# Maximum chunks one further ahead, last projection a unit apart, deviation chain behind the GELU, first transfers reordered

**Profile.** How to read it: one execution, slowest core, us unless ns; L and a number is a source line. 1 busy time by engine, 2 the same in 40 slices (tenths; PEclk the granted TensorE clock), 3 DMA queues, 4 the chain that set the end, 5 groups by cost and what they waited for, 6 DMA issues and landing times.

```text
span 1901.8 us, 81213 instructions
## 1 busy us (share of the span) xinstructions
PE 1731.2 (91%) x36352; PEld 1101.8 (58%) x36352; DVE 1304.8 (69%) x2256; ACT 1186.8 (62%) x2162; POOL 489.8 (26%) x599
## 2 busy tenths in 40 slices
PE   6589988989989998999989999899998999999996
PEld 4155555555655655656556566656655565765663
DVE  5567776857758676777748677586775867677752
ACT  1066665767657675666746667566764766666783
POOL 2131112303413043221523114131342304311040
PEclk8689999999999999999999999999999999999998
DMA  7546327343363425454363542626336351434200
GB/s 253 112 125 161 97 76 140 82 121 102 97 126 98 125 81 101 122 132 117 88 108 91 139 109 78 136 68 153 98 93 128 82 140 53 112 92 107 64 4 12
DMA packets 162914, 200.91 MB, mean 106 GB/s; under 512 B 44046, under 2 KB 120238, under 8 KB 162310
## 3 DMA queue, kind: packets, MB, share of 16 engines
q1 hardware_dynamic: 161205, 191.30, 41.1%
q10 hardware_dynamic: 1168, 4.22, 0.6%
q0 software_dynamic: 192, 0.20, 0.0%
HBM read 147.44 MB, written 48.20 MB: 103 GB/s over the span
## 4 chain that ended last, share of the span: by engine, by line
PE 62%; DVE 13%; SPq 6%; POOL 5%; issue 5%; DMA 5%; ACT 2%; another core or an unknown queue 0%; POOLq 0%; ACTq 0%
PE p_misc L1318 21%; PE p_sc L1318 13%; PE p_acc L1371 13%; PE p_mx L1318 13%; DVE maxes L1053 8%; SPq L559 2%; SPq L489 2%; DMA scr_k<-parts 2%; POOL parts L735 2%; DVE rest L1143 2%; POOL g_t L759 1%; DMA scr_ones<-max_parts 1%; POOL z L756 1%; DMA scr_max<-max_rows 1%; POOL parts L733 1%
## 5 line engine op out<-in xcount | busy, mean ns | idle before, releaser
L936 ACT ACTIVATE prob<-p_sc 128x512 f32<-128x512 f32 (+1 forms) x1664 | 960.4, 598 | 509.4 <-PE p_sc L1318 477.4
L1053 DVE TENSOR_REDUCE maxes<-p_mx 128x1 f32<-128x802 f32 x1024 | 985.6, 984 | 408.1 <-PE p_mx L1318 391.7
L1318 PE MATMUL p_sc<-qst,kst 100*32 100x256 bf16 x13056 | 728.4, 276 | 18.9 <-DMA qst<-scr_max 14.1
L1318 PE MATMUL p_mx<-kst,qst 97*32 97x401 bf16 x8192 | 587.9, 342 | 49.4 <-DVE maxes L1053 29.7
L1318 PEld LDWEIGHTS p_sc<-qst,kst 100*32 100x32 bf16 x13056 | 416.7, 98 | 283.0 <-ACT prob L936 39.7
L1371 PE MATMUL p_acc<-prob,vals 128*17 128x256 f32 x6656 | 561.6, 384 | 4.8 <-issue 4.5
L1371 PEld LDWEIGHTS p_acc<-prob,vals 128*17 128x17 f32 x6656 | 214.6, 98 | 185.6 <-issue 68.0
L1318 PEld LDWEIGHTS p_mx<-kst,qst 97*32 97x32 bf16 x8192 | 249.3, 97 | 98.1 <-DVE maxes L1053 68.3
L735 POOL TENSOR_TENSOR parts<-rest,parts 128x512 bf16<-128x512 f32 (+1 forms) x139 | 136.1, 980 | 234.9 <-DVE parts L1145 219.1
L768 POOL TENSOR_TENSOR o_pair<-o_tr,o_rec 128x128 f32<-128x128 f32 x64 | 25.7, 402 | 453.9 <-DVE o_rec L1082 453.3
L1318 PE MATMUL p_misc<-ctxt,w 128*32 128x512 f32 (+1 forms) x1056 | 116.3, 518 | 9.2 <-DVE max_rows L1131 6.2
(11 more groups left out here) (137 smaller groups left out, 1023.2 us busy)
## 6 DMA issues: line engine op xcount, KB each, us to landing
kst<-scr_k SPq DMA_DIRECT2D x384, 200.1 KB
scr_k<-parts SPq DMA_DIRECT2D x94, 384.0 KB, 3.7
ctxt<-in_ctx_turned_dram SPq DMA_DIRECT2D x36, 384.0 KB, 5.2
ctxn<-in_ctx_dram SPq DMA_DIRECT2D x32, 384.0 KB
qst<-scr_q SPq DMA_DIRECT2D x378, 32.0 KB, 2.9
ctxn<-in_ctx_turned_dram SPq DMA_DIRECT2D x28, 384.0 KB
scr_q<-parts SPq DMA_DIRECT2D x15, 384.0 KB, 2.9
g_t<-scr_rstd SPq DMA_DIRECT2D x7, 800.5 KB, 4.9
```

The source lines that it names most:

```text
L936: act.activation(prob[0:rows, u % 2, 2 * half:2 * half + 2, :].rearrange("p h t -> p (h t)"), p_sc[0:rows, half, :], ACT.Exp).then_inc(exp ...
L1053: dve.tensor_reduce(maxes[:, c:c + 1], p_mx[:, c % 2, :, 0:CW], AX.XY, ALU.max).then_inc(chunk_done, 1)
L1318: ins = mm(into[r0:r1, :], weights[:, r0:r1], moving, start=start, stop=stop)
```

**Old kernel.**

| what | value |
|---|---|
| median of 3 runs | 1903.46 us (1900.06 to 1905.67) |
| profiled execution, own time | 1903.59 us |
| span of the profile | 1901.8 us |
| TensorE busy | 1731.2 us (91%), granted clock 0.961 |
| VectorE busy | 1304.8 us (69%) |
| ScalarE busy | 1186.8 us (62%) |
| GpSimd busy | 489.8 us (26%) |
| first score matmul of block 0 | at 99.3 us |

**Task.**

```python
# layer 0: layer norm of the context, no norm of the queries
a = layer_norm(ctx, ln_gamma, ln_beta)
Q, K, V = heads(x @ Wq.T), heads(a @ Wk.T), heads(a @ Wv.T)
x = x + tanh(gate) * (softmax(mask(Q @ K.T / 4)) @ V) @ Wo.T
# layer 1: layer norm of the queries, plain context, MLP behind
q, k, v = heads(layer_norm(x) @ q_w + q_b), heads(ctx @ k_w + k_b), heads(ctx @ v_w + v_b)
hidden = softmax(q @ k.T / 4) @ v @ cproj_w + cproj_b + x
out = hidden + gelu(layer_norm(hidden) @ fc_w + fc_b) @ proj_w + proj_b
```

**Modification.** Four things are changed.

- `EARLY` goes from 6 to 7: one chunk more is made before block 0, and from then on each chunk comes one place earlier. Three entries of the second list of `DOUBLES` move by a unit. `MAXIMA_AT` stays as it was, so that the last chunk of the group turned at unit 8 is made at unit 6 and no longer at unit 7.
- The second half of the last projection (`PJ`, 1) runs at units 44 to 46, no longer at 43 to 45, in the blocks that have it.
- The chain that makes the context's reciprocal deviation moves: the variance from unit 37 to 39 (VectorE), the root from 38 to 41 (GpSimd), its store from 40 to 43, its spread from 47 to 48. GpSimd's last GELU step is at unit 38.
- Ahead of block 0, the first transfer of `x_turned` goes to ScalarE's queue; the store of the ones goes ahead of the context's loads, its placing behind the store of the queries; other weights and biases (`load_the_rest`, `w1`, `wfc`, `wpj`), the second context load and the scaled context's loads come later.

```diff
@@ chunks and pieces
-           {1, 3, 8, 13, 16, 21, 27, 30, 34, 37, 40, 49})
-EARLY = 6
+           {1, 3, 8, 12, 16, 21, 26, 29, 34, 37, 40, 49})
+EARLY = 7
...
-        ... **tiles_at("PJ", 42, 45)},
+        ... **tiles_at("PJ", 42, 46)},
...
-RSTD_OUT_AT = 40
-RSTD_IN_AT = 47
+VAR_AT = 39
+ROOT_AT = 41
+RSTD_OUT_AT = 43
+RSTD_IN_AT = 48
@@ sync queue, ahead of block 0
-            sp.dma_start(y[:, :, :], x_turned[0]).then_inc(xt_in, 16)
-            sp.wait_ge(const_made, 1)
+            sp.wait_ge(const_made, 2)
+            sp.dma_start(scr_ones, early_ones[:, :, :].rearrange("p k a -> p (k a)")).then_inc(ones_out, 16)
             for k in range(CTX_PARTS + 1):
                 ctx_load(sp, 0, k)
             for k in range(CTX_PARTS + 1):
                 js = turned_part(k)
                 sp.dma_start(ctxt[:, js, :, :], ctx_turned[0, :, js, :, :]).then_inc(turned_in, 16)
-            with nc.allow_non_contiguous_dma(reason="rows of ones, once"):
+            def load_the_rest():
                 sp.dma_start(xin[0][:, :, :], x[0].rearrange("(p t) d -> p t d", t=TT)).then_inc(x_in, 16)
-                sp.wait_ge(const_made, 2)
-                sp.dma_start(scr_ones, early_ones[:, :, :].rearrange("p k a -> p (k a)")).then_inc(ones_out, 16)
+                sp.dma_start(wo[:, :, :, :], w_out).then_inc(loaded, 16)
...
+            def place_ones():
                 sp.wait_ge(ones_out, 16)
...
-            sp.wait_ge(mask_made, 1)
-            sp.dma_start(scr_mask, mask_h).then_inc(mask_stored, 16)
-            sp.wait_ge(mask_stored, 16)
+            def store_mask():
+                sp.wait_ge(mask_made, 1)
+                sp.dma_start(scr_mask, mask_h).then_inc(mask_stored, 16)
...
+                    if first and piece == ("K", 0, 0):
+                        hold(sp, mask_stored, 16)
...
                     if blk.n0 < 0 and kind == "Q":
+                        place_ones()
+                        store_mask()
+                    if blk.n0 < 0 and piece == ("K", 0, 0):
+                        load_the_rest()
+                    if blk.n0 < 0 and piece == ("K", 0, 2):
                         hold(sp, ctx_stats, 1)
                         for k in range(CTX_PARTS + 1):
                             ctx_load(sp, 1, k)
...
                         store_rstd(1)
-                        for k in range(CTX_PARTS + 1):
-                            load_scaled(1, k)
                     if blk.n0 < 0 and piece == ("MX", NG):
                         hold(sp, parts_out[0], 16 * blk.uses_through(8, 0))
                         spread_rstd(1)
+                        for k in range(CTX_PARTS + 1):
+                            load_scaled(1, k)
@@ GpSimd
-                    if loads_ctx(blk) and u == max(STATS_AT) + 2:
+                    if loads_ctx(blk) and u == ROOT_AT:
                         inverse_root(mv[:, :, 1], rstd[:, :], next_prep_b(blk), ctx_var, ctx_eps, ctx_rstd)
@@ ScalarE
+            act.dma_start(y[:, :, :], x_turned[0]).then_inc(xt_in, 16)
...
-            act.dma_start(wo[:, :, :, :], w_out).then_inc(loaded, 16)
-            act.dma_start(w1[:, :, :, :], wqkv1).then_inc(loaded, 16)
-            act.dma_start(wfc[:, :, :], w_fc).then_inc(loaded, 16)
-            act.dma_start(wpj[:, :, :], w_pj).then_inc(loaded, 16)
...
+                    if blk.n0 < 0 and piece == ("K", 0, 1):
+                        act.dma_start(w1[:, :, :, :], wqkv1).then_inc(loaded, 16)
+                        act.dma_start(wfc[:, :, :], w_fc).then_inc(loaded, 16)
+                        act.dma_start(wpj[:, :, :], w_pj).then_inc(loaded, 16)
@@ VectorE
-                    if loads_ctx(blk) and u == max(STATS_AT) + 1:
+                    if loads_ctx(blk) and u == VAR_AT:
                         ctx_var_all(next_prep_b(blk))
```

More of the change, by code:

```diff
@@ L55 @@
 DOUBLES = ({1, 3, 11, 14, 18, 24, 27, 31, 37, 40, 43, 51},
-           {1, 3, 8, 13, 16, 21, 27, 30, 34, 37, 40, 49})
-EARLY = 6
+           {1, 3, 8, 12, 16, 21, 26, 29, 34, 37, 40, 49})
+EARLY = 7
 for doubles in DOUBLES:
-    assert all(sum(n - 5 <= u < n + 8 for u in doubles) == 3 for n in (13, 26, 39))
-    assert sum(u < 8 for u in doubles) == 2 and sum(u >= 47 for u in doubles) == EARLY - 5
+    assert all(sum(n - 6 <= u < n + 7 for u in doubles) == 3 for n in (13, 26, 39))
+    assert sum(u < 7 for u in doubles) == 2 and sum(u >= 46 for u in doubles) == 1
 MAXIMA_AT = {8: ("MX", 1), 21: ("MX", 2), 34: ("MX", 3), 47: ("MX", 4)}
@@ L84 @@
     3: {4: ("XT",), 5: ("WO", 0), 6: ("WO", 1), 11: ("HT",), 16: ("Q",), **k_at(1, 3, 10, 14, 18, 23, 25, 28),
-        **tiles_at("FC", 13, 20, 27, 33), **tiles_at("V", 7, 30, 36, 38, 49, 51, 31), **tiles_at("PJ", 42, 45)},
+        **tiles_at("FC", 13, 20, 27, 33), **tiles_at("V", 7, 30, 36, 38, 49, 51, 31), **tiles_at("PJ", 42, 46)},
     14: {5: ("WO", 0), 7: ("WO", 1), 17: ("XT",), 20: ("Q",), **k_at(11, 13, 15, 16, 23, 26, 29, 30),
          **tiles_at("V", 33, 36, 39, 42, 45, 49, 50)},
-    15: {5: ("WO", 0), 6: ("WO", 1), 11: ("HT",), **tiles_at("FC", 13, 20, 27, 33), **tiles_at("PJ", 42, 45)},
+    15: {5: ("WO", 0), 6: ("WO", 1), 11: ("HT",), **tiles_at("FC", 13, 20, 27, 33), **tiles_at("PJ", 42, 46)},
     16: dict(enumerate([("WO", 0), ("WO", 1), ("HT",), ("FC", 0), ("FC", 1), ("FC", 2), ("FC", 3),
@@ L505, in _ @@
                 sp.dma_start(ctxt[:, js, :, :], ctx_turned[0, :, js, :, :]).then_inc(turned_in, 16)
-            with nc.allow_non_contiguous_dma(reason="rows of ones, once"):
+            def load_the_rest():
                 sp.dma_start(xin[0][:, :, :], x[0].rearrange("(p t) d -> p t d", t=TT)).then_inc(x_in, 16)
-                sp.wait_ge(const_made, 2)
-                sp.dma_start(scr_ones, early_ones[:, :, :].rearrange("p k a -> p (k a)")).then_inc(ones_out, 16)
+                sp.dma_start(wo[:, :, :, :], w_out).then_inc(loaded, 16)
+                sp.dma_start(pj_bias[:, :], pj_b.unsqueeze(0).broadcast_to([P, D])).then_inc(loaded, 16)
+                sp.dma_start(tgate, gate.unsqueeze(0).broadcast_to([P, 1])).then_inc(loaded, 16)
+                sp.dma_start(hid[:, 0, :], o_b.unsqueeze(0).broadcast_to([P, D])).then_inc(loaded, 16)
+            def place_ones():
                 sp.wait_ge(ones_out, 16)
@@ L516, in _ @@
                              ).then_inc(ones_in, 16)
-            sp.dma_start(pj_bias[:, :], pj_b.unsqueeze(0).broadcast_to([P, D])).then_inc(loaded, 16)
-            sp.dma_start(tgate, gate.unsqueeze(0).broadcast_to([P, 1])).then_inc(loaded, 16)
-            sp.dma_start(hid[:, 0, :], o_b.unsqueeze(0).broadcast_to([P, D])).then_inc(loaded, 16)
-            sp.wait_ge(mask_made, 1)
-            sp.dma_start(scr_mask, mask_h).then_inc(mask_stored, 16)
-            sp.wait_ge(mask_stored, 16)
+            def store_mask():
+                sp.wait_ge(mask_made, 1)
+                sp.dma_start(scr_mask, mask_h).then_inc(mask_stored, 16)
             def split_out(blk, piece):
```

**Outcome.** The kernel now needs 2.6% less time.

The kernel after took 1852.58 us (median of four runs, 1847.09 to 1860.86) against 1903.05 us of the kernel before: a ratio of 0.9739, with a 95% interval of 0.9700 to 0.9778. That is 50 us, 2.6%.

A forecast was written before the change was run, and what follows sets the result against it. TensorE was taken to bound the blocks (busy 91%), transfers the stretch before block 0; 31 us in the blocks plus 5 and 3 us ahead made 39, from 1903 to 1864, stated as 1868 us, 8 in 10 between 1848 and 1888.

The forecast's parts named there:

- TensorE's waits in the blocks: In the blocks: three waits shrink, at the turn 20 us, the copy 4 us, the GELU 7 us; together 31 us.
- Ahead of block 0: Before block 0, where transfers bind: 3 us from the store of the ones and 5 us from the last maxima.
- The last step: Whole kernel: the summed 1864 us was raised to 1868 us, as removed waits seldom come back whole.
- the 20 us that the forecast had for the turn: Blocks, turn of the maxima: with VectorE's split made a unit earlier, 20 of the 25.7 us of waits go.
- The copy of the turned rows: Blocks, piece behind the turn: its 13.1 us wait, still behind the same unit's reductions, falls by 4 us.
- the chunks' own waits for reductions: Blocks: the 25.3 us of chunks waiting for reductions were left as they are.
- The GELU: Blocks, last projection: of 9.1 us waiting for the GELU, which stood behind the root on GpSimd, 7 us go.
- the store of the ones: Ahead of block 0: it took 17.25 us behind the context's loads; freeing it counts 3 us net.
- The counter-term: Ahead of block 0: weights taken off the start return beside the fetch of the keys, about 2.8 MB, 7 us.
- the maxima: Ahead of block 0: the last maxima took 12.64 us to get out behind the scaled context; 5 us gained.
- The strongest way to a slower time: Chunk waits take back the blocks' 31 us and late loads delay the first keys by 13 us: 1916 us; slower 0.04.

**Why the prediction came out right, and which of its terms were off.**

The forecast was 1868 us with a range of 1848 to 1888; 1852.6 us lies inside, 15 us under the likeliest value. TensorE's waits in the blocks were named rightly as what the change removes. For them 31 us were forecast, and the blocks gave 53.6 us in the traces. Of these, 32.7 us are idle time of TensorE, close to the forecast; 20.9 us are busy time of the same matmuls at a higher clock, a term that the forecast put at nothing. Ahead of block 0 it had 8 us, and nothing measurable came. So it is in part luck that the time lies in the range: the clock left out and the gain at the start that did not come go opposite ways, and so do some of the single waits. The last step, 4 us taken off because removed waits seldom come back whole, went the wrong way.

**The main cause** is that the chunks run one further ahead, so that VectorE splits a group's maxima a unit before TensorE turns them, and TensorE no longer waits there. That wait was 25.7 us in all before and 2.6 us after. With the chunks one further ahead and nothing else, the kernel was 34.5 us faster (ratio 0.9800, 0.9759 to 0.9841); with the same lead, but the split put back into its old unit, only 12 us (0.9937, 0.9903 to 0.9971), and the wait at the turn was 22.1 us again. The difference, 1.37% or some 26 us, give or take 10, is the earlier split. Put back in the whole change, the split cost 0.71%, some 13 us, give or take 11. Both are clear of zero, and the 20 us that the forecast had for the turn lie between them.

**The clock was left out.** A wait of 0.6 to 1.3 us at the turn came beside other short waits, and behind several of them TensorE ran at 1.2 GHz (granted clock 0.50) for some microseconds. Such stretches sum to 78.5 us in the blocks of the trace before and 37.5 us in that of after, one execution each; that of before had a mean granted clock of 0.961, lower than the mean of 0.9685 to 0.9716 in the runs of the same kernel beside the experiments. With dummy matmuls put into these waits, and the split as late as ever, the kernel was 8.5 us faster (ratio 0.9957, 0.9932 to 0.9981), and the mean granted clock of its runs was 0.9735 against 0.9697, an estimated 14 us less at 1.2 GHz, worth 7 us. So part of a wait's price is paid behind it. It is not shown that all the stretches that went hang on the turn: with the split put back, in either of the two ways, they summed to 44.4 us and not to 78.5.

**The copy of the turned rows was said to wait 4 us less.** It did not: that wait rose from 13.1 to 15.7 us. The copy still stands behind the reductions of its own unit on VectorE, and these did not become fewer. Not to count the chunks' own waits for reductions was about right: 25.3 us before, 22.4 us after.

**The GELU was sized at 7 us; the deviation chain's new place gave 24** (ratio 0.9862, 0.9813 to 0.9911, with the chain moved alone), the second largest part of the gain. The mechanism was right: the root of 2.44 us stood ahead of the last GELU step on GpSimd, and the wait of 9.1 us vanished. The rest is only in part accounted for. The mean granted clock rose from 0.9697 to 0.9738, an estimated 16 us less at 1.2 GHz, worth 8 us, with an uncertainty nearly as large. Gaps of TensorE that no releaser explains were 19.6 to 25.9 us in four traces with the chain moved and 24.7 to 30.8 us in five without, some 5 us less; the forecast did not name these gaps, though with 29.3 us they were more than any wait that it did. Which of the moved instructions closed them was not tried. The other late part, the projection a unit later, shows no gain of its own: both together gave 0.9866.

**Ahead of block 0 some 8 us were forecast, and nothing measurable came.** With the new order of the transfers alone the ratio was 1.0022 (0.9996 to 1.0049), and in the trace of the whole change the first value product starts 1.7 us earlier. Of the 8 us, 3 were for the store of the ones: 10 us freed, less 7 for the weights that return beside the fetch of the keys. The counter-term was named but undersized. The weights taken off the start came back just ahead of the first keys, and the second context load was issued 4 us later, right ahead of the last piece of keys: between 30 and 62 us 8.06 MB were moved, 4.80 MB before. That piece took 10.1 us to get out instead of 4.5, and the first chunk made for block 0, which waits for the keys, began at 60.6 us instead of 56.7. The other 5 us were for the maxima; they took 10.2 us to get out instead of 12.6, so 2.5 us came. The queue that was freed early was filled again at the point that counts.

The parts alone multiply to 0.9690 (0.9800 x 0.9866 x 1.0022), the whole is 0.9739 (0.9700 to 0.9778): the gains of the chunks and of the chain may overlap a little, as both take away stretches at 1.2 GHz, but the difference is within the noise. The strongest way to a slower time, that chunk waits take back what the turn gives, did not occur. Open is what makes up the 12 us that the lead gives with the split in its old place; in that trace the chunks waited 18.2 us for reductions and not 25.3.

**What to carry to other kernels.**

A short wait of the engine that bounds the kernel is to be looked up on the engine that releases it: if what it needs stands there directly ahead of it in program order, a unit's lead for that one item can take the wait away, as here, without making the item faster. Price such a wait with the clock behind it: look at the granted clock in the few microseconds that follow, and count the slow stretch at half its length. When transfers are taken from the start, follow them to where they land again; the time counts only if they don't come to lie ahead of the next thing that is waited for.

**What the hardware showed beyond expectation.**

- Behind waits of about a microsecond came a stretch at 1.2 GHz. In one block of the kernel before, TensorE was busy for 5.45 of 7.3 us, its longest wait was 1.27 us, and then the granted clock was 0.50 for 3.4 us.
- More work made the kernel faster: with about a hundred extra matmuls in the blocks, which nobody reads, the time fell by 0.43% (0.19 to 0.68).
- The time of one kernel differs between chips by as much as a part of this change is worth: the kernel before took 1884 us on one chip, 1891 and 1892 us on two others, and 1903 us beside the whole change.
